# A macaron block with routed experts: fewer results stored ahead of the later fetches, and the last exponentials and gates placed behind the last expert phase

## The chip, the core and the metric

The kernel runs on one core of one Trainium2 chip. Its time is that of one execution on the device in microseconds (us); what is compared is the median of several runs. The engines are PE (matrix products), DVE (VectorE), ACT (ScalarE), POOL (GpSimd) and SP (the queue that issues plain DMAs). All five run their own instruction streams and meet only at semaphores. Indirect DMAs, whose row addresses stand in a tile, are issued by POOL.

## The reference

A block of three parts works on `x` of 4 x 512 tokens with 128 features. Each part normalises its input (layer norm without weights) and adds its result:

```python
x = x + 0.5 * ffn(layernorm(x))
x = x + attn(layernorm(x))          # one head, causal, 4 sequences
x = x + 0.5 * ffn(layernorm(x))     # the same weights again
```

`ffn` is a mixture of 8 experts: a softmax over 8 router logits, the best two experts of a token, their probabilities renormalised to a sum of 1, and for each of the two `gelu(x @ w1[e]) @ w2[e]` with 512 hidden features, weighted and added.

## The kernel before

**Blocks.** The 2048 tokens are 16 tiles of 128, in two groups of 8 tiles. A routing gives every (token, pick) pair a slot, so that the rows of one expert lie together in blocks of 128 rows. Each of the two mixtures has one expert phase over 39 blocks (`SHARED_BLOCKS`). The first 9 of them (`SURE_BLOCKS`) are certain to be filled by group 0 alone, and blocks below 23 (`MAX_BLOCKS`) can hold rows of group 0; the other 30 need the routing of group 1. Neighbouring blocks are handled as packs; the last phase has packs of 1, 2, 3, 3 blocks (the sure ones, numbers 18 to 21), then 1, 2, 3, 4, 4, 4, 4, 3, 2, 2, 1 (numbers 22 to 32). `sure_end(1)` is 22, the first pack that needs the second routing.

**The last expert phase by engine.** POOL fetches the token rows of a block into `xb` with an indirect DMA (`gather_in`, line 435). PE transposes a pack (`turn`, line 1201), DVE copies it to `xT_pack` (`copy_xT`, line 938), PE makes the first product (line 1213), ACT applies gelu (line 513) and copies the next expert's `w1` (line 507), PE makes the second product (line 1227), and DVE copies the result to `y_last` (`copy_y`, line 949). POOL then sends each block's rows to their places in `final_rows` in HBM (`store_final`, line 457). When all rows of a group are back, SP loads them in order (`load_final`, line 342), DVE adds them to `xs` with their gates (`combine`, line 985), and SP writes the output (`store_out`, line 359).

**Order on POOL.** POOL's stream is written out by hand: the fetches of the four sure packs, eight normalisations for group 1, the stores of packs 18 to 20, the 30 later fetches, and the stores of packs 21 to 32:

```python
for n in range(PACKS, sure_end(1) - 1):
    store_final(n)
for n in range(sure_end(1), ALL_PACKS):
    gather_in(n)
for n in range(sure_end(1) - 1, ALL_PACKS):
    store_final(n)
```

A store waits for `y_copied` of its pack. The first later fetch waits for `rows_known`, which DVE raises when the addresses `row_in` of the second routing are written (lines 895 and 897, in `route_last`). That routing runs on DVE and PE beside the sure blocks: picks, slots, one-hot tiles (lines 794 to 805), and a product on PE that turns them into row numbers (line 1187). Group 0 is counted as returned when the blocks below 23 are stored (`returned[0]`), group 1 with the rest.

**The last routing's exponentials and gates.** DVE subtracts each token's largest logit and scales the rest (`scale_shifted(3)`, line 725). ACT's `exp_logits(3)` (line 495) runs inside its expert phase, at step 12 of `beside`, between two gelus. The gates of both groups (`gates`, lines 914 to 923, nine small instructions each) are pieces of the chain `late_gates`, taken one by one beside the expert blocks on DVE from block 9 on. After the phase DVE runs `combine` for group 0 and then for group 1.

Of the kernel before, what the change touches and what calls it, by code (L numbers as in the profile page):

```python
# [45 lines left out]
PACKS, ALL_PACKS = len(SHARED_PACKS), len(PACK_SIZES)  # L46
# [12 lines left out]
def macaron(nc, x, q_w, k_w, v_w, router_w, w1, w2, out):  # L59
    with ExitStack() as ctx:  # L60
# [110 lines left out]
        def h_of(c):  # L171
            return h_ps[(c - PHASE_STARTS[phase_of(c)]) % H_BANKS]
# [82 lines left out]
        RANKS_BESIDE = 5  # L255
        THIRD_ROWS_BESIDE = 4
        THIRD_PIECES = (0, 1, 2, 5, 6)
        LAST_EXP_BESIDE = 12
        FIRST_RANKS_BESIDE = 1
        FIRST_ROWS_BESIDE = 7  # L260
        SECOND_EXP_BESIDE = 18
# [11 lines left out]
        def pack_of(c):  # L273
            return max(n for n in range(ALL_PACKS) if PACK_STARTS[n] <= c)
# [5 lines left out]
        def sure_end(m):  # L280
            return m * PACKS + SURE_PACKS[m]
# [91 lines left out]
        def _(pool):  # L373
# [36 lines left out]
            def normalise_rows(r):  # L410

                g = r % GROUPS
                if r >= 2:
                    pool.wait_ge(xn_stored[g], 16)
                pool.wait_ge(rstd_ready, RSTD_OF_ROWS[r])
                for t in range(GT):
                    n = g * GT + t
                    pool.tensor_scalar(xn[g][:, t, :], xs[:, n, :], moments[:, n, 0:1], rstd[:, n:n + 1],  # L418
                                       ALU.subtract, ALU.mult).then_inc(xn_ready, 1)
# [47 lines left out]
            for n in range(PACKS, sure_end(1)):  # L467
                gather_in(n)
            normalise_rows(3)
            for n in range(PACKS, sure_end(1) - 1):  # L470
                store_final(n)
            for n in range(sure_end(1), ALL_PACKS):
                gather_in(n)
            for n in range(sure_end(1) - 1, ALL_PACKS):
                store_final(n)


# [1 line left out]
        def _(sc):  # L479
            def copy_nT(n, h):  # L480
                g, idx = group_of_norm(n), 2 * n + h
                sc.wait_ge(nT_written, idx + 1)

                nc.scalar.copy(nT[g][:, h, :], nT_ps(n, h)[:]).then_inc(nT_copied, 1)  # L484
# [8 lines left out]
            def exp_logits(r):  # L493
                sc.wait_ge(shifted_ready, r + 1)
                nc.scalar.activation(expd[r % GROUPS][:], shifted[r % GROUPS][:], ACT.Exp).then_inc(expd_ready, 1)
# [3 lines left out]
            def expert_phase(m, beside):  # L499
                first, end = PHASE_STARTS[m], PHASE_STARTS[m + 1]  # L500
                sc.wait_ge(routed, GROUPS * m + 1)
                offset = offset_reader(sc, offset_regs, m)

                def copy_w1(c):
                    if c >= WIDE_BUFS:
                        sc.wait_ge(h_ready, c - WIDE_BUFS + 1)
                    nc.scalar.copy(w1_block[c % WIDE_BUFS][:], w1_sb[:, bass.ds(offset(c), H)]).then_inc(w1_copied, 1)  # L507

                def gelu(c):
                    sc.wait_ge(h_ready, c + 1)  # L510
                    if c >= WIDE_BUFS:
                        sc.wait_ge(y_ready, pack_of(c - WIDE_BUFS) + 1)
                    nc.scalar.activation(act[c % WIDE_BUFS][:], h_of(c)[:], ACT.Gelu).then_inc(act_ready, 1)  # L513

                copy_w1(first)
                copy_w1(first + 1)
                beside(0)
                beside(1)
                copy_w1(first + 2)
                copy_w1(first + 3)  # L520
                late = range(first + SURE_BLOCKS, first + SURE_BLOCKS + H_BANKS) if m else ()
                for c in range(first, end):
                    gelu(c)
                    if c + H_BANKS < end and c + H_BANKS not in late:
                        copy_w1(c + H_BANKS)
                    if m and c == first + SURE_BLOCKS - 1:
                        for ahead in late:
                            copy_w1(ahead)
                    beside(c - first + 2)
# [64 lines left out]
            def route_last(s):  # L594
                if s == TRANSPOSES_BESIDE:
                    copy_nT(NORM_OF_ROUTE[3], 0)
                if s == TRANSPOSES_BESIDE + 1:
                    copy_nT(NORM_OF_ROUTE[3], 1)
                if s == LAST_EXP_BESIDE:
                    exp_logits(3)  # L600

            expert_phase(1, route_last)


        @block.vector
        def _(dve):
# [115 lines left out]
            def scale_shifted(r):  # L722

                g = r % GROUPS
                v.tensor_tensor(shifted[g][:], shifted[g][:], per_tile(rstd[:, g * GT:(g + 1) * GT]),
                                ALU.mult).then_inc(shifted_ready, 1)
                yield True
# [182 lines left out]
            def gates(r):  # L910

                g = r % GROUPS
                dve.wait_ge(expd_ready, r + 1)
                yield from following(v.tensor_reduce(den[:], expd[g][:], AX, ALU.add))
                yield from following(v.reciprocal(prob1[:], den[:]))
                yield from following(v.tensor_tensor(work[:], expd[g][:], picks[g][:, 1, :].rearrange("p (t e) -> p t e", e=E), ALU.mult))
                yield from following(v.tensor_reduce(prob2[:], work[:], AX, ALU.add))
                yield True
                yield from following(v.tensor_tensor(prob2[:], prob2[:], prob1[:], ALU.mult))
                yield from following(v.scalar_tensor_tensor(den[:], prob1[:], TOPK_EPS, prob2[:], ALU.add, ALU.add))  # L920
                yield from following(v.reciprocal(den[:], den[:]))
                yield from following(v.scalar_tensor_tensor(gate[g][:, 0, :], prob1[:], 0.5, den[:], ALU.mult, ALU.mult))
                yield from following(v.scalar_tensor_tensor(gate[g][:, 1, :], prob2[:], 0.5, den[:], ALU.mult, ALU.mult))
                yield True

            def rest(pieces):
                for _ in pieces:
                    pass

            def expert_phase(m, beside, rows_ended=None):  # L930
                first = PHASE_STARTS[m]

                def copy_xT(n):
                    columns = slice(0, len(blocks_of(n)) * P)
                    dve.wait_ge(xT_ready, n + 1)
                    if n >= 2:
                        dve.wait_ge(h_ready, PACK_STARTS[n - 1])
                    v.tensor_copy(xT_pack[n % 2][:, columns], xT_ps[:, columns]).then_inc(xT_copied, 1)  # L938

                def copy_y(n):  # L940
                    size = len(blocks_of(n))
                    here = yb_pack[n % PACK_BUFS][:, 0:size, :]
                    dve.wait_ge(y_ready, n + 1)
                    if n >= PACKS:
                        b = PACK_STARTS[n] - PHASE_STARTS[1]
                        here = y_last[:, b:b + size, :]
                    elif n >= PACK_BUFS:
                        dve.wait_ge(y_stored[n % PACK_BUFS], 16 * packs_until(n - PACK_BUFS, 0))
                    v.tensor_copy(here.rearrange("p j d -> p (j d)"),  # L949
                                  y_ps[n % 2][:, 0:size * D]).then_inc(y_copied, 1)  # L950

                packs = packs_of_phase(m)
                copy_xT(packs[0])
                beside(0)
                beside(1)
                for n, turn_at in first_product_at(m):
                    waits_for_rows = m and n == sure_end(m) - 1
                    for j, c in enumerate(blocks_of(n)):
                        if not m:
                            beside(c - first + 2)  # L960
                        if j == turn_at and n + 1 in packs and not waits_for_rows:
                            copy_xT(n + 1)
                        if m:
                            beside(c - first + 2)
                    if n > packs[0] and not (m and n == sure_end(m)):
                        copy_y(n - 1)
                    if waits_for_rows:
                        rows_ended()
                        copy_y(n)
                        copy_xT(n + 1)  # L970
                copy_y(packs[-1])
# [132 lines left out]
            rest(third_route)  # L1104

            pieces = route_last()
            late_gates = chain(scale_shifted(3), gates(2), gates(3))

            def beside_last(s):
                if s == 0:  # L1110
# [8 lines left out]
                rest(finals_last())  # L1119

            expert_phase(1, beside_last, rows_ended)
            for g in range(GROUPS):
                for q in range(GT // 2):
                    combine(GROUPS + g, pair_of(q))
# [283 lines left out]
```

## Time and profile before

| what | us |
|---|---|
| median of 3 runs | 293.52 (293.24 to 294.48) |
| the profiled execution | 293.4 |
| its span, from the first to the last instruction | 291.6 |
| busy: PE / DVE / ACT / POOL | 222.6 / 148.8 / 125.2 / 165.8 |

In a timeline row the first two numbers are the start, in us from the span's start, and the duration in us; then come the engine, the line, the operation, the tile written and the tile read, and how many instructions the row merges. Brackets hold the idle time of the engine ahead of the row and what ended it; "issue" means that nothing which the profile shows was waited for.

### The profile page before, as it was taken

How to read it: one execution, taken by the hardware profiler on the slowest of the kernel's cores; microseconds unless marked ns; L12 is line 12 of the kernel's file. 1: busy time of each engine (PE TensorE's matmuls, PEld its weight loads, DVE VectorE, ACT ScalarE, POOL GpSimd, SP SyncE). 2: the span in 40 equal slices, each digit the busy share in tenths (PEclk: the TensorE clock that was granted, in tenths of full speed). 3: DMA queues.
4: the chain of work that ended last, by engine and by line, in shares of the span. 5: the costliest groups of instructions: out<-in, count | busy, mean ns of one | idle time of the engine just before them, and what ended most of it. 6: DMA issues, size and time to landing. Idle time of an engine off the chain costs nothing.

```text
span 291.6 us, 5626 instructions
## 1 busy us (share of the span) xinstructions
PE 222.6 (76%) x1839; PEld 205.2 (70%) x1839; DVE 148.8 (51%) x587; ACT 125.2 (43%) x243; POOL 165.8 (57%) x196
## 2 busy tenths in 40 slices
PE   7439899999999986996385769991899999995000
PEld 7438799899899973675153468891889999995000
DVE  5898663314214574789826976785252111215105
ACT  3146527595466411651032257422476655530000
POOL 4446527777547716760710027947777777777730
PEclk9656999999999997998577999998599999999555
DMA  6992213233622321210010001021212241126325
GB/s 191 360 270 105 59 38 89 79 79 102 79 59 74 92 82 36 57 54 0 2 72 1 0 11 54 20 100 38 56 54 54 53 53 55 53 61 212 99 81 171
DMA packets 21787, 23.37 MB, mean 80 GB/s; under 512 B 3240, under 2 KB 16816, under 8 KB 21760
## 3 DMA queue, kind: packets, MB, share of 16 engines
q1 hardware_dynamic: 16832, 12.72, 14.0%
q0 software_dynamic: 4768, 9.77, 13.7%
q10 hardware_dynamic: 160, 0.53, 0.5%
q8 instruction: 16, 0.26, 0.4%
q14 instruction: 11, 0.09, 0.1%
HBM read 14.75 MB, written 8.26 MB: 79 GB/s over the span
## 4 chain that ended last, share of the span: by engine, by line
PE 36%; POOL 22%; issue 19%; DVE 16%; DMA 5%; ACT 1%; POOLq 0%; DVEq 0%; ACTq 0%
PE bank L1213 14%; PE bank L1227 13%; POOL xb L435 10%; POOL final_rows L457 10%; DVE xs L985 3%; PE bank L1201 2%; DMA xb<-xn_rows,row_in 2%; POOL xn L418 2%; DVE at_row L805 2%; PE bank L1166 1%; DVE xT_pack L938 1%; DMA y_rows<-final_rows 1%; PE bank L1149 1%; DVE stats L642 1%; PE bank L1273 1%
## 5 line engine op out<-in xcount | busy, mean ns | idle before, releaser
L435 POOL DMA_INDIRECT xb<-xn_rows,row_in x78 | 74.1, 951 | 60.8 <-issue 48.4
L1213 PE MATMUL bank<-xT_pack,w_block 128*128 128x128 f32 x624 | 84.8, 281 | 5.1 <-DVE xT_pack L938 5.1
L1213 PEld LDWEIGHTS bank<-xT_pack,w_block 128*128 128x128 f32 x624 | 77.4, 196 | 7.5 <-DVE xT_pack L938 7.5
L1227 PE MATMUL bank<-w_sb,act 128*128 x624 | 81.3, 277 | 0.4 <-ACT act L513 0.4
L1227 PEld LDWEIGHTS bank<-w_sb,act 128*128 128x128 f32 x624 | 75.7, 194 | 0.8 <-issue 0.8
L513 ACT ACTIVATE act<-bank 128x512 f32<-128x512 f32 x78 | 46.7, 598 | 62.9 <-PE bank L1213 62.7
L507 ACT COPY w_block<-w_sb 128x512 f32 x78 | 47.1, 614 | 14.3 <-issue 7.5
L457 POOL DMA_INDIRECT final_rows<-y_last,final_row x39 | 38.9, 997 | 14.4 <-issue 11.3
L938 DVE COPY xT_pack<-bank 128x256 f32<-128x256 f32 (+3 forms) x33 | 15.6, 473 | 57.3 <-PE bank L1201 56.8
L446 POOL DMA_INDIRECT y_rows<-slots_out,slot_of x32 | 30.2, 944 | 21.5 <-DMA slots_out<-yb_pack 12.4
L418 POOL TENSOR_SCALAR xn<-xs,moments,rstd 128x128 f32<-128x128 f32 x24 | 19.1, 806 | 17.6 <-DVE rstd L667 17.6
L985 DVE SCALAR_TENSOR_TENSOR xs<-y_rows,gate,xs 128x128 f32<-128x128 f32 x64 | 17.6, 344 | 14.1 <-DMA y_rows<-final_rows 14.1
L1201 PE MATMUL bank<-ident,xb 128*128 128x128 f32 x78 | 14.7, 283 | 8.3 <-DMA xb<-xn_rows,row_in 8.2
L949 DVE COPY y_last<-bank 128x256 f32<-128x256 f32 (+3 forms) x15 | 7.5, 503 | 21.6 <-PE bank L1227 21.5
L949 DVE COPY yb_pack<-bank 128x256 f32<-128x256 f32 (+3 forms) x18 | 7.9, 444 | 16.4 <-PE bank L1227 16.3
L1201 PEld LDWEIGHTS bank<-ident,xb 128*128 128x128 f32 x78 | 9.6, 144 | 9.2 <-DMA xb<-xn_rows,row_in 6.4
L542 ACT ACTIVATE act<-bank,neg_max 128x128 f32<-128x128 f32 (+3 forms) x16 | 8.4, 526 | 16.6 <-DVE neg_max L1017 16.6
L1309 PE MATMUL bank<-act 128*128 128x128 f32 x80 | 12.3, 289 | 3.1 <-ACT act L551 3.1
L484 ACT COPY nT<-bank 128x512 f32<-128x512 f32 x12 | 6.6, 586 | 17.9 <-PE bank L1149 17.9
L642 DVE BATCH_NORM_STATS2 stats<-xs 128x6 f32<-128x128 f32 x48 | 13.1, 280 | 1.5 <-DMA xs<-in_L_attn_x 1.1
L1309 PEld LDWEIGHTS bank<-act 128*128 128x128 f32 x80 | 10.3, 194 | 4.7 <-ACT act L551 4.7
L1289 PE MATMUL bank<-nT,QT 128*128 128x128 f32 (+3 forms) x32 | 12.1, 476 | 0.0
(169 smaller groups left out, 239.7 us busy)
## 6 DMA issues: line engine op xcount, KB each, us to landing
w_sb<-in_L_ffn_w SPq DMA_DIRECT2D x8, 512.0 KB, 8.2
y_rows<-final_rows SPq DMA_DIRECT2D x8, 256.0 KB, 4.0
xn_rows<-xn SPq DMA_DIRECT2D x3, 512.0 KB, 2.6
xb<-xn_rows,row_in POOLq DMA_INDIRECT x78, 2.6
xs<-in_L_attn_x SPq DMA_DIRECT2D x4, 256.0 KB, 3.7
out<-xs SPq DMA_DIRECT2D x8, 128.0 KB, 1.8
slots_out<-yb_pack SPq DMA_DIRECT2D x7, 128.0 KB
slots_out<-yb_pack SPq DMA_DIRECT2D x4, 192.0 KB
```

Of the source, the lines that this page charges most:

```text
L418: pool.tensor_scalar(xn[g][:, t, :], xs[:, n, :], moments[:, n, 0:1], rstd[:, n:n + 1], ALU.subtract, ALU.mult).then_inc(xn_ready, 1)
L435: pool.indirect_dma_start(xb[:, b, :], None, tokens, bass.IndirectOffsetOnAxis(ap=row_in[m][:, b:b + 1], axis=0)).then_inc(x_fetched[n], 16)
L446: pool.indirect_dma_start(y_rows[g][:, t, k, :], None, slots_out[0:(MAX_BLOCKS, SHARED_BLOCKS)[g] * P, :], bass.IndirectOffsetOnAxis(ap=sl ...
L457: pool.indirect_dma_start(final_rows, bass.IndirectOffsetOnAxis(ap=final_row[:, b:b + 1], axis=0), y_last[:, b, :], None).then_inc(returne ...
L507: nc.scalar.copy(w1_block[c % WIDE_BUFS][:], w1_sb[:, bass.ds(offset(c), H)]).then_inc(w1_copied, 1)
L513: nc.scalar.activation(act[c % WIDE_BUFS][:], h_of(c)[:], ACT.Gelu).then_inc(act_ready, 1)
L938: v.tensor_copy(xT_pack[n % 2][:, columns], xT_ps[:, columns]).then_inc(xT_copied, 1)
L985: add = v.scalar_tensor_tensor(tile, y_rows[g][:, t, k, :], gate[g][:, k, t:t + 1], tile, ALU.mult, ALU.add)
L1201: mm = nc.tensor.transpose(xT_ps[:, j * P:(j + 1) * P], xb[:, c - first, :], ident[:])
L1213: mm = nc.tensor.matmul(h_of(c)[:, q * P:(q + 1) * P], w1_block[c % WIDE_BUFS][:, q * P:(q + 1) * P], xT_pack[n % 2][:, j * P:(j + 1) * P] ...
L1227: mm = nc.tensor.matmul(y_ps[n % 2][:, j * D:(j + 1) * D], act[c % WIDE_BUFS][:, q * P:(q + 1) * P], w2_sb[:, bass.ds(at + q * D, D)], sta ...
L1309: mm = nc.tensor.matmul(unit_ps(i, h)[:, 0:D], probs_T[h][:, j * P:(j + 1) * P], V[h][:, j, :], start=(j == 0), stop=(j == i))
```

## The change

On POOL, the stores of only two packs (18 and 19, three blocks) stand ahead of the later fetches; pack 20 with its three blocks is stored behind them. On ACT, `exp_logits(3)` moves from step 12 of the last expert phase to behind that phase. On DVE, `gates(3)` is taken out of the chain beside the blocks and runs behind the phase, ahead of all combines.

```diff
--- before.py
+++ after.py
@@ -255,7 +255,6 @@
         RANKS_BESIDE = 5
         THIRD_ROWS_BESIDE = 4
         THIRD_PIECES = (0, 1, 2, 5, 6)
-        LAST_EXP_BESIDE = 12
         FIRST_RANKS_BESIDE = 1
         FIRST_ROWS_BESIDE = 7
         SECOND_EXP_BESIDE = 18
@@ -467,11 +466,11 @@
             for n in range(PACKS, sure_end(1)):
                 gather_in(n)
             normalise_rows(3)
-            for n in range(PACKS, sure_end(1) - 1):
+            for n in range(PACKS, sure_end(1) - 2):
                 store_final(n)
             for n in range(sure_end(1), ALL_PACKS):
                 gather_in(n)
-            for n in range(sure_end(1) - 1, ALL_PACKS):
+            for n in range(sure_end(1) - 2, ALL_PACKS):
                 store_final(n)
 
 
@@ -596,10 +595,9 @@
                     copy_nT(NORM_OF_ROUTE[3], 0)
                 if s == TRANSPOSES_BESIDE + 1:
                     copy_nT(NORM_OF_ROUTE[3], 1)
-                if s == LAST_EXP_BESIDE:
-                    exp_logits(3)
 
             expert_phase(1, route_last)
+            exp_logits(3)
 
 
         @block.vector
@@ -1104,7 +1102,7 @@
             rest(third_route)
 
             pieces = route_last()
-            late_gates = chain(scale_shifted(3), gates(2), gates(3))
+            late_gates = chain(scale_shifted(3), gates(2))
 
             def beside_last(s):
                 if s == 0:
@@ -1119,6 +1117,7 @@
                 rest(finals_last())
 
             expert_phase(1, beside_last, rows_ended)
+            rest(gates(3))
             for g in range(GROUPS):
                 for q in range(GT // 2):
                     combine(GROUPS + g, pair_of(q))
```

## Rows read from the trace of the kernel before

**Rows 1.** The page: chain that ended last, whole span, by engine

```profile
PE 36%; POOL 22%; issue 19%; DVE 16%; DMA 5%; ACT 1%; POOLq 0%; DVEq 0%; ACTq 0%
```

**Rows 2.** Chain of waits from 190 to 292 us: shares by line, then pieces

```profile
by line: POOL final_rows L457 28.5%; POOL xb L435 27.9%; issue 24.7%; DVE xs L985 3.9%; DMA y_rows<-final_rows 3.1%; DVE at_row L805 2.3%; DMA final_rows<-y_last,final_row 2.2%; POOLq L60 1.1%; DVE y_last L949 0.8%; DVE in_block L794 0.7%; 
...
279.76 2.22 DMA final_rows<-y_last,final_row
...
282.00 3.13 DMA y_rows<-final_rows
```

**Rows 3.** Timeline of POOL, 176 to 204 us

```profile
192.99 0.96 POOL L457 DMA_INDIRECT final_rows<-y_last,final_row  x1 [0.30 <-issue]
196.73 0.96 POOL L457 DMA_INDIRECT final_rows<-y_last,final_row  x1 [2.78 <-DVE y_last L949]
197.99 1.60 POOL L457 DMA_INDIRECT final_rows<-y_last,final_row  x1 [0.30 <-issue]
...
201.16 1.00 POOL L435 DMA_INDIRECT xb<-xn_rows,row_in  x1 [0.30 <-issue]
```

**Rows 4.** Timeline of DVE, 176 to 204 us

```profile
193.14 2.36 DVE L805 TENSOR_TENSOR at_row<-col_no,slot_row 128x1024 f16<-128x1024 f32 x2
195.42 0.55 DVE L949 COPY y_last<-bank 128x384 f32<-128x384 f32 x1
...
197.82 0.17 DVE L897 CAST row_in<-bank 128x16 int32<-128x16 f32 x1
197.90 0.85 DVE L824 TENSOR_TENSOR past_seg<-any_block_no,seg_end 1x690 f32<-1x690 f32 x1
198.79 0.86 DVE L826 TENSOR_REDUCE expert_f<-past_seg 1x30 f32<-1x690 f32 x1
```

**Rows 5.** Timeline of DVE, 40 to 46 us (first expert phase)

```profile
40.12 0.16 DVE L884 CAST row_in<-bank 128x16 int32<-128x16 f32 x1
```

**Rows 6.** Timeline of POOL, first expert phase: the 10th and the 28th fetch

```profile
41.03 0.94 POOL L435 DMA_INDIRECT xb<-xn_rows,row_in  x1 [6.38 <-DVE row_in L884]
...
63.49 0.94 POOL L435 DMA_INDIRECT xb<-xn_rows,row_in  x1 [0.30 <-issue]
```

**Rows 7.** Timeline of POOL, 190 to 292 us: stores behind the fetches

```profile
238.72 0.99 POOL L457 DMA_INDIRECT final_rows<-y_last,final_row  x1 [0.30 <-issue]
...
242.56 0.96 POOL L457 DMA_INDIRECT final_rows<-y_last,final_row  x1 [0.30 <-issue]
...
258.98 0.96 POOL L457 DMA_INDIRECT final_rows<-y_last,final_row  x1 [0.30 <-issue]
260.24 0.96 POOL L457 DMA_INDIRECT final_rows<-y_last,final_row  x1 [0.30 <-DVE y_last L949]
...
269.08 0.97 POOL L457 DMA_INDIRECT final_rows<-y_last,final_row  x1 [0.31 <-issue]
270.36 1.53 POOL L457 DMA_INDIRECT final_rows<-y_last,final_row  x1 [0.30 <-issue]
```

**Rows 8.** Timeline of DVE, 200 to 292 us

```profile
248.16 0.69 DVE L949 COPY y_last<-bank 128x512 f32<-128x512 f32 x1 [3.91 <-PE bank L1227]
...
266.57 0.29 DVE L949 COPY y_last<-bank 128x128 f32<-128x128 f32 x1 [0.47 <-PE bank L1227]
266.78 4.28 DVE L985 SCALAR_TENSOR_TENSOR xs<-y_rows,gate,xs 128x128 f32<-128x128 f32 x16
285.16 4.29 DVE L985 SCALAR_TENSOR_TENSOR xs<-y_rows,gate,xs 128x128 f32<-128x128 f32 x16 [14.11 <-DMA y_rows<-final_rows]
```

**Rows 9.** Timeline of SP, 200 to 292 us

```profile
261.22 1.78 SPq L342 DMA_DIRECT2D y_rows<-final_rows  x4
```

**Rows 10.** Groups by line, 196 to 281 us: count, busy us, mean ns

```profile
L495 ACT ACT_TABLE_LOAD x1 | 1.3, 1283 | 0.0
...
L916 DVE TENSOR_TENSOR work<-expd,picks 128x64 f32<-128x64 f32 x2 | 0.5, 229 | 0.1
...
L495 ACT ACTIVATE expd<-shifted 128x64 f32<-128x64 f32 x1 | 0.3, 257 | 0.0
```

## The prediction, made before the change was built

> **What bounds the kernel now.** I began with the page's chain of waits [rows 1]: PE leads over the whole span, but POOL and issue hold 41% together. Since a chain over the span mixes stages, I asked for the chain of the last 100 us alone [rows 2]. There POOL's stores (`final_rows`) and fetches (`xb`) are 56% and "issue" (mostly the 0.30 us between two of POOL's instructions) another 25%, while no PE line is named. The end runs: last store issued at 279.76, landed 2.22 us later, `y_rows` loaded in 3.13 us, then DVE's sixteen combines and the output stores.
>
> POOL's own timeline around the change [rows 3] shows where this begins. The stores of the first two packs end at 193.95, POOL idles 2.78 us until DVE has copied `y_last` of the third pack, stores its three blocks from 196.73 on, and starts the 30 later fetches at 201.16. From 196.73 to the last store POOL never pauses longer than 0.30 us: 3 stores, 30 fetches, 33 stores. So what counts is the moment at which POOL enters that run, and the number of instructions in it.
>
> DVE's timeline tells what the fetches need [rows 4]: the last write of `row_in` (line 897) ends at 197.82 + 0.17 = 197.99. Before the change it falls inside the third pack's stores, so POOL did useful work while the addresses were being formed. That is the cover which the edit to the order takes away.
>
> **Part 1: three stores go behind the 30 fetches.** Nothing is removed from POOL; it issues the same 66 indirect DMAs. After 193.95 it now waits for `row_in`, known at 197.99. From that write to the first fetch I take the same step of the first expert phase: `row_in` ends at 40.12 + 0.16 = 40.28 [rows 5] and the fetch starts at 41.03 [rows 6], 0.75 us; from the end of the `y_last` copy (195.42 + 0.55 [rows 4]) to the store at 196.73 it is 0.76. So the first fetch starts at 198.74, 2.42 us sooner than 201.16.
>
> The 30 fetches took 238.72 - 201.16 = 37.56 us [rows 3, 7], so the stores behind them now begin at 236.30. There are 36 of them, not 33. One store costs its 0.96 and the gap, measured over 21 steps: (269.08 - 242.56) / 21 = 1.263 us [rows 7]; three more are 3.79 us. The last store therefore starts at 279.76 - 2.42 + 3.79 = 281.13, **1.37 us later**. The same from the other side: POOL enters its run 198.74 - 196.73 = 2.01 us later, and one of the three old stores, at 197.99, took 1.60 instead of 0.96, 0.64 us that I take to stay behind.
>
> That 0.64 is the uncertain term. Only one other transfer in this run is as slow, the store at 270.36 with 1.53 [rows 7]. Bounds: both slow stores turn normal, 1.37 - 0.57 = 0.80; the first comes back at a new place, 2.01. For going: the store at 197.99 begins inside DVE's line 824 (197.90, 0.85 long [rows 4]) and is longer by about the 0.76 that was left of it, and now POOL stands idle there. For coming back: in program order the two are the 85th and the 142nd indirect DMA (39 fetches, 32 gathers, 9 fetches and 3 stores stand ahead of 196.73), which could be something recurring every 57; but the 28th, at 63.49, took an ordinary 0.94 [rows 6]. I take the middle value, 1.37.
>
> A rule of the Trainium skill (SBUF — State Buffer, "Who interferes with whom") bears on this: a VectorE instruction with two SBUF inputs contends with a GpSimd instruction that reads SBUF, and the later one blocks. By that rule line 824 held the store, the 0.64 is gone, and the sum is 1.37. The trace is split: line 805 also has two SBUF inputs and ran from 193.14 to 195.50 over the store at 192.99, which took 0.96 [rows 3, 4]. Without the rule the 0.64 may return, and the sum is 2.01.
>
> The rest of the path is moved, not lengthened: returned rows, load of group 1, its combines and output stores follow the last store by the same steps [rows 2, 8].
>
> What the three stores pass on the way: the return of group 0 counts the blocks below 23, whose last one was the 17th store behind the fetches, at 258.98 [rows 7]; SP loaded at 261.22 [rows 9]. Now it is the 20th, at 236.30 + 19 x 1.263 = 260.30, so that load is issued 1.3 us later. SP has only group 0's outputs behind it before it must wait for group 1 anyway. Cost nothing: DVE idles 14.11 us between the two groups' combines [rows 8].
>
> **What the sooner fetches bring.** PE's first transposition, and with it the later expert blocks, can start up to 2.42 us earlier. That is worth nothing, because the stores lag far behind the results: the store at 260.24 takes a block that DVE had copied by 248.16 + 0.69 = 248.85, 11.4 us before, and the very last one was copied by 266.57 + 0.29, 12.9 us before 279.76 [rows 7, 8]. PE, DVE and ACT finish into POOL's backlog.
>
> **Part 2: the exponentials move.** ACT loses, between two gelus, a table load of 1.28 us and an exponential of 0.26 [rows 10], and I estimate the load back to the gelu table at the same 1.28: 2.8 us out of a phase that has the slack just named, hence nothing. The first load and the exponential now come behind the last gelu, 1.54 us in all, in part beside PE's last products and DVE's last copies.
>
> **Part 3: the gates move.** `gates(3)`, nine DVE instructions, went beside the phase; now they stand between the last `y_last` copy and the combines of both groups. The longest of the nine is line 916 with 0.23 [rows 10]; with the 0.04 that stands between two dependent ones (198.75 to 198.79 [rows 4]), at most 9 x 0.27 = 2.4 us. If no cover at all were left, group 0's combines (from 266.78, 4.28 long [rows 8]) would move by 1.54 + 2.4 = 3.9 us, out of 14.11 us idle. Cost nothing; only group 0's output stores on SP come later, and they too end before group 1's load.
>
> **Sum.** 0 + 1.37 + 0 + 0. The profiled execution took 293.4 us (span 291.6 and 1.8 around it), so 294.8; it lies 0.1 under the median of the three runs, 293.52, against which I forecast **294.9 us**, 0.47% slower. A measurement of this kernel can tell about 0.5% (1.47 us) from no change, and the forecast stands just below that.
>
> **The rivals.**
> *The slow transfer returns* among the fetches or later: +2.01, 295.5 us. For it the spacing of 57, against it the ordinary 28th and the DVE instruction beside the 85th. 30%.
> *Both slow stores go*, because DVE's instructions fall differently beside POOL's: +0.80, 294.3. For it, group 0's combines lie beside the second one and start at another moment; against it, they still lie beside three or four stores. 12%.
> *Faster: the expert phase sets the end.* Then the sooner fetches give 2.4 us back, 291.0, and the table loads perhaps more. The place is the wait of a later store for `y_copied`; it decides from the point at which a pack is copied after POOL has come to it. Against it are the 11.4 and 12.9 us of backlog, which the change makes larger. 4%.
> *Slower: exponential and gates in the open*, +1.4 + 3.9, 298.8. It decides once group 0's combines run into group 1's load, over 14 us later than now. 1%.
> Mishaps that I can't name, all slower, 3%.
>
> **How the numbers follow.** The forecast, with 50%, is 0.1 us under the bound; the runs before lie over a microsecond apart, so I split it 30 within, 20 slower. Within 0.5%: 30 + 12 + 3 of the returning slow transfer = 45%. Slower: 20 + 27 + 1 + 3 = 51%. Faster 4%. The range goes from 294.0 (294.3 less 0.3 for the spread of medians) to 296.0 (295.5 and 0.5), leaving out some 15%.
>
> **What would show it.** Right: POOL idle between its third store and the first later fetch for about 4.8 us, released by `row_in`, the fetch at about 198.7; 36 unbroken stores, the last at about 281.1; group 1's combines at about 286.5; PE's last product earlier than before, and no earlier end. The DVE gates stand behind the last copy with the idle time after group 0 still over 10 us. The 0.64 is settled by looking for stores or fetches of more than 1.5 us and what DVE does beside them. Wrong: a later store released by `y_last`, a first fetch much before 198.7, or stores whose step isn't 1.26.

## The result, and the profile after

The changed kernel takes 297.91 us, the median of 4 runs (297.48 to 299.09), beside 293.38 us for the kernel before in the same set of runs (also 4 runs); the ratio is 1.0155 with a 95% interval from 1.0115 to 1.0196. Here and below a ratio leaves out single runs that lay over 1.5% above the fastest of their kernel, and is not simply the quotient of the two medians. The forecast was 294.9, 0.47% slower, and the range ended at 296.0. The direction was forecast, the size is about three times the forecast and outside the range.

The profiled execution took 297.76 us with a span of 296.0, 4.4 us more than the span before. First POOL's timeline of the changed kernel around the place of the change:

```profile
194.27 0.96 POOL L456 DMA_INDIRECT final_rows<-y_last,final_row  x1 [0.30 <-issue]
200.83 0.99 POOL L434 DMA_INDIRECT xb<-xn_rows,row_in  x1 [5.60 <-DVE row_in L895]
```

This answers to [rows 3]. The third store ends at 195.23, and POOL waits 5.60 us for `row_in`. The wait was forecast, at 4.8 us. The reason stands in DVE's timeline of the same kernel:

```profile
199.89 0.16 DVE L895 CAST row_in<-bank 128x16 int32<-128x16 f32 x1
199.97 0.85 DVE L822 TENSOR_TENSOR past_seg<-any_block_no,seg_end 1x690 f32<-1x690 f32 x1
```

The last write of `row_in` ends at 200.05, not at 197.99 [rows 4]: 2.06 us late, in a part of the program that the change does not touch. From there to the first fetch it is 0.78 us, where 0.75 was taken from the first phase. Then POOL's later stores:

```profile
238.34 1.00 POOL L456 DMA_INDIRECT final_rows<-y_last,final_row  x1 [0.30 <-issue]
...
259.85 0.96 POOL L456 DMA_INDIRECT final_rows<-y_last,final_row  x1 [0.30 <-DVE y_last L947]
...
268.69 1.02 POOL L456 DMA_INDIRECT final_rows<-y_last,final_row  x1 [0.30 <-issue]
270.02 1.01 POOL L456 DMA_INDIRECT final_rows<-y_last,final_row  x1 [0.31 <-issue]
271.33 2.32 POOL L456 DMA_INDIRECT final_rows<-y_last,final_row  x1 [0.30 <-issue]
273.95 0.96 POOL L456 DMA_INDIRECT final_rows<-y_last,final_row  x1 [0.30 <-issue]
...
284.04 0.96 POOL L456 DMA_INDIRECT final_rows<-y_last,final_row  x1 [0.30 <-issue]
```

The 30 fetches took 238.34 - 200.83 = 37.51 us, and an ordinary store with its gap 1.26, both as before [rows 3, 7]. One store, at 271.33, took 2.32 us. What DVE did meanwhile, in its timeline of the changed kernel:

```profile
240.40 0.69 DVE L947 COPY y_last<-bank 128x512 f32<-128x512 f32 x1 [3.78 <-PE bank L1226]
...
266.29 0.29 DVE L947 COPY y_last<-bank 128x128 f32<-128x128 f32 x1 [0.47 <-PE bank L1226]
266.50 0.21 DVE L912 TENSOR_REDUCE den<-expd 128x8 f32<-128x64 f32 x1
...
268.32 0.17 DVE L921 SCALAR_TENSOR_TENSOR gate<-prob,den 128x8 f32<-128x8 f32 x1
268.53 4.29 DVE L983 SCALAR_TENSOR_TENSOR xs<-y_rows,gate,xs 128x128 f32<-128x128 f32 x16
289.47 4.35 DVE L983 SCALAR_TENSOR_TENSOR xs<-y_rows,gate,xs 128x128 f32<-128x128 f32 x16 [16.66 <-DMA y_rows<-final_rows]
```

Group 0's combines run from 268.53 to 272.82, and the slow store ends at 273.65, 0.83 us behind them. Before, the combines ended at 271.06 and the slow store at 271.89 [rows 7, 8]: 0.83 again. The first slow store of before, at 197.99, ended at 199.59, 0.84 behind line 824 [rows 3, 4]. The late gates stand where they were expected, 2.0 us between the last copy and the combines, with 16.66 us idle behind.

So the 4.4 us of the span are: 2.06 from the later `row_in`; 1.43 from the reordering, seen from `row_in` and with both holds beside the combines taken out (82.63 - 81.20, table below), where 1.37 was forecast; 0.79 from the longer hold (2.32 - 1.53); and 0.12 behind the last store (296.0 - 284.04 beside 291.6 - 279.76).

One trap stands on the page of the changed kernel, in its chain by engine:

```profile
PE 58%; DVE 14%; issue 12%; POOL 9%; DMA 5%; POOLq 0%; ACT 0%; DVEq 0%; ACTq 0%
```

After [rows 1] this looks as if the bound had moved from POOL to PE. It has not: the chain leaves POOL at the store of 259.85, put down to `y_last`. That is the 18th store behind the fetches and belongs to pack 26, whose copy had ended at 241.09, and POOL stood idle for its ordinary 0.30 us. The copy that the chain names ended at 259.59 and is that of pack 29, whose first store is only the 29th: the wait of a later pack was put down to the store that came next.

### The profile page after: what moved, and what is told of

It is laid out like the page before. It is cut to its first block, busy times and chain, and to the rows that moved or that the text cites. A ratio compares the mean times of both kernels' runs of the same rounds, so it can differ in the third digit from the quotient of the medians.

```text
span 296.0 us, 5625 instructions
## 1 busy us (share of the span) xinstructions
PE 224.7 (76%) x1839; PEld 207.8 (70%) x1839; DVE 148.0 (50%) x587; ACT 123.9 (42%) x242; POOL 165.9 (56%) x196
## 4 chain that ended last, share of the span: by engine, by line
PE 58%; DVE 14%; issue 12%; POOL 9%; DMA 5%; POOLq 0%; ACT 0%; DVEq 0%; ACTq 0%
PE bank L1212 24%; PE bank L1226 23%; POOL final_rows L456 6%; PE bank L1200 3%; DVE xs L983 3%; DMA xb<-xn_rows,row_in 3%; POOL xn L417 2%; POOL xb L434 1%; PE bank L1165 1%; DVE xT_pack L936 1%; DMA y_rows<-final_rows 1%; PE bank L1148 1%; DVE stats L640 1%; PE bank L1272 1%; PE bank L1328 1%
## 5 line engine op out<-in xcount | busy, mean ns | idle before, releaser
L1212 PE MATMUL bank<-xT_pack,w_block 128*128 128x128 f32 x624 | 86.5, 285 | 5.1 <-DVE xT_pack L936 5.1
L1212 PEld LDWEIGHTS bank<-xT_pack,w_block 128*128 128x128 f32 x624 | 79.1, 200 | 7.6 <-DVE xT_pack L936 7.6
```

The costliest lines, as they stand in the source:

```text
L1212: mm = nc.tensor.matmul(h_of(c)[:, q * P:(q + 1) * P], w1_block[c % WIDE_BUFS][:, q * P:(q + 1) * P], xT_pack[n % 2][:, j * P:(j + 1) * P] ...
```

## The experiments

Every median is compared with that of the kernel before in the same set of runs: 295.13 us for the first four kernels, 294.46 for the next four, 294.75 for the last four. These have 29 to 35 runs, and a single run of the kernel before lay anywhere between 292.1 and 298.2.

### Both kernels profiled a second time

No edit. Of the kernel before was expected:

> The kernel before, unchanged, profiled a second time. Theory (chance of the clock): the fall of the granted PE clock to half in the stage from 181 to 184.5 us, which the profile after shows and the profile before does not, comes and goes from execution to execution; then row_in of the second routing is written anywhere between 198 and 200 us in either kernel, and the time is 293.4 within 0.5%. Rival (the change brings it): row_in is written at 198.0 within 0.3 us again, with the clock full from 175 to 190 us.

Measured: 295.53 us against 295.13, ratio 1.0014 (0.9981 to 1.0046); `row_in` ended at 201.46, the profiled execution took 298.17 us. The median and `row_in` both lie beyond what was expected, 293.4 within 0.5% and 198 to 200 us. Of the changed kernel:

> The changed kernel, unchanged, profiled a second time. Chance of the clock: in this profile row_in may be written near 198 instead of 200.05, and the profiled execution is then about 2 us shorter than the first one; the median stays over that of before by 1.4 (POOL enters its run 2.0 us later, one slow store of 0.64 gone) to 2.9 us (a longer slow store beside group 0's combines). Rival (the change brings it): row_in again at 200.0 within 0.3, and 4.3 to 4.6 us over before.

Measured: 297.93 against 295.13, 2.80 us more, ratio 1.0102 (1.0053 to 1.0151, 6 runs); `row_in` ended at 199.28 and two stores beside the combines took 1.10 and 3.11. The median difference is inside the expected 1.4 to 2.9 us; the profiled execution took 297.66 us, no shorter than the first one, since its stores were held longer. So the unchanged kernel can be 3.5 us late at `row_in`, later than the changed one in either profile. The place of the loss was not always the one named: the clock was full from 181 to 184.5 in both of these profiles. Windows of the kernel before, first execution (columns: stretch, length, busy us and instructions of PE, its weight loads, DVE, ACT, POOL, granted clock, DMA share, GB/s):

```profile
20.00:36.00 16.00, 12.76 (x127) 11.51 (x128) 12.26 (x50) 9.92 (x19) 8.81 (x9) 0.77 0.27 90
181.00:184.50 3.50, 2.80 (x25) 2.56 (x24) 1.97 (x7) 2.08 (x4) 2.85 (x5) 1.00 0.16 50
```

The same of its second profile:

```profile
20.00:36.00 16.00, 13.44 (x112) 12.73 (x113) 11.29 (x47) 8.55 (x18) 8.78 (x9) 0.55 0.27 94
```

And of the changed kernel, first profile:

```profile
20.00:36.00 16.00, 13.19 (x122) 12.11 (x122) 11.75 (x48) 9.55 (x20) 8.78 (x9) 0.66 0.29 96
181.00:184.50 3.50, 3.50 (x18) 3.50 (x18) 0.89 (x4) 1.23 (x3) 2.86 (x4) 0.52 0.17 50
```

At 0.52 PE was at its lower level of 1.2 GHz almost throughout, at 1.00 at 2.4 GHz; at 0.52 it issued 18 products in 3.5 busy us, at 1.00 25 in 2.8. In the 5 us ahead PE was busy 4.81 us in the one profile and 4.87 in the other, so what it did there does not tell the two apart.

What the fall of the clock costs can be read from a point of POOL's stream, the start of the eight normalisations for group 1, at which the first two profiles are 0.37 us apart, as at the fetch some 5 us ahead of it (178.94 and 179.31). It stands here first in the kernel before, then in the changed one, then in the kernel of the old order with group 0's combines by tile (further below):

```profile
183.66 6.26 POOL L418 TENSOR_SCALAR xn<-xs,moments,rstd 128x128 f32<-128x128 f32 x8
```

```profile
184.03 6.26 POOL L417 TENSOR_SCALAR xn<-xs,moments,rstd 128x128 f32<-128x128 f32 x8
```

```profile
182.48 6.27 POOL L418 TENSOR_SCALAR xn<-xs,moments,rstd 128x128 f32<-128x128 f32 x8
```

From there to the end of `row_in` it is 14.33 us in the first, 16.02 in the second and 16.00 in the third. The third has the old order, and its clock fell too:

```profile
180.00:183.50 3.50, 3.44 (x18) 3.20 (x17) 0.45 (x2) 1.26 (x3) 2.91 (x4) 0.59 0.20 56
```

Over all fourteen profiles of this document the distance is 14.3 to 14.5 us in nine and 16.0 to 16.2 in five, and the clock fell around 181 us in these five alone. Two of the five have the old order, three the new one. So of the 2.06 us between the first two profiles 1.69 come with the fall of the clock there, and 0.37 were there ahead of it; neither needs the change. In the second profile of the kernel before the delay is of another place: its tenth fetch of the first phase starts at 43.49, not at 41.03 [rows 6], behind the stretch from 20 to 36 us in which its clock was 0.55.

### Each half of the change alone

The order alone:

```diff
-            for n in range(PACKS, sure_end(1) - 1):
+            for n in range(PACKS, sure_end(1) - 2):
                 store_final(n)
...
-            for n in range(sure_end(1) - 1, ALL_PACKS):
+            for n in range(sure_end(1) - 2, ALL_PACKS):
```

> Only the third pack's stores go behind the fetches; exponentials and gates stay beside the phase. POOL theory: the whole cost of the change is here, so the time equals that of the changed kernel within 0.7 us, with the last store 35 steps behind the first store after the fetches, and one slow store beside group 0's combines. Rival (the moved exponentials and gates cost): the time is nearer to that of before, by 2 us or more under the changed kernel.

Measured: 296.86 against 295.13, ratio 1.0045 (1.0014 to 1.0076), 1.07 us under the changed kernel. Exponentials and gates alone (the rest of the change's diff):

> Only exponentials and gates move behind the phase; three packs are stored ahead as before. POOL theory: no change, within 0.7 us of before, since DVE idles some 14 us behind group 0's combines and the stores lag 11 us behind the results. Rival (the moved work costs): 2 us or more over before.

Measured: 294.61 against 295.13, ratio 0.9971 (0.9943 to 0.9999). The order alone fell short of the changed kernel by more than the 0.7 us allowed, and by less than the rival's 2 us. Still the order alone costs time clear of the scatter, and the moved work alone costs nothing that shows; whether the two together cost more than the order alone is left open here.

### The combines of group 0 left out, in both orders

```diff
-            for g in range(GROUPS):
-                for q in range(GT // 2):
-                    combine(GROUPS + g, pair_of(q))
+            for t in range(GT):
+                dve.wait_ge(final_loaded[0][t // 2], 16)
+                v.reciprocal(row_inv[:, t:t + 1], row_sum[:, t:t + 1]).then_inc(combined, 1)
+            for q in range(GT // 2):
+                combine(GROUPS + 1, pair_of(q))
```

> Order of before; the last phase's combine of group 0 is left out, so its half of the output lacks the second mixture, and eight small one-input DVE instructions stand in its place. Lock theory (a store that meets DVE's run of two-input combines is held until 0.83 us after the run's last end): no store behind the fetches takes over 1.1 us; the store beside line 824 still takes 1.60 to 1.65; from the end of the row_in write to the start of the last store 81.2 to 81.3 us, and the time falls by about 1.3 us against before. Rival (the slow store recurs with a count of transfers): a store of 1.5 us or more is still there.

> The changed kernel, its combine of group 0 left out in the same way. Lock theory: no transfer over 1.1 us anywhere behind row_in; from row_in to the last store 82.5 to 82.6 us, 1.3 us over before without that combine, which is the 2.0 us of idle POOL less the 0.65 of the store beside line 824; the medians of the two differ by about 1.3 us. Rival (the changed order or the late gates cost more than that): over 2 us between the two.

Measured: 293.18 and 295.57 against 294.46, ratios 0.9963 (0.9934 to 0.9991) and 1.0053 (1.0018 to 1.0088). No store behind the fetches was slow in either, and the old order became 1.28 us faster, as expected. But the two differ by 2.39 us, not 1.3, which was the sign of the rival. Part of the reason is in POOL's timeline of the old order without that combine, where the store beside line 824 was expected to take 1.60 to 1.65 again:

```profile
198.86 0.96 POOL L457 DMA_INDIRECT final_rows<-y_last,final_row  x1 [0.30 <-issue]
```

and DVE's of the same kernel:

```profile
198.89 0.87 DVE L824 TENSOR_TENSOR past_seg<-any_block_no,seg_end 1x690 f32<-1x690 f32 x1
```

Here the store began 0.03 us before line 824 and was not held. In the second profile of the unchanged kernel it began 0.06 us behind it and was (POOL, then DVE):

```profile
201.43 1.64 POOL L457 DMA_INDIRECT final_rows<-y_last,final_row  x1 [0.31 <-issue]
```

```profile
201.37 0.86 DVE L824 TENSOR_TENSOR past_seg<-any_block_no,seg_end 1x690 f32<-1x690 f32 x1
```

A tenth of a microsecond decides over 0.65 us. Where the store gets in first, the change has no held store to spare and costs the whole idle time: 82.55 - 80.36 = 2.19 us from `row_in` to the last store, of the 2.39 between the medians.

In that kernel of the old order the next store began at 200.12, inside line 826 (199.80 to 200.66), which has one input, and took an ordinary 0.95. So it is not any DVE instruction that holds a store.

### More two-input work on DVE beside the stores

```diff
+            for h in range(2):
+                for t in range(GT):
+                    v.scalar_tensor_tensor(xa[h][:, t, :], y_rows[0][:, t, h, :], gate[0][:, h, t:t + 1],
+                                           xa[h][:, t, :], ALU.mult, ALU.add)
```

These stand behind group 0's combines, in the old order.

> Order of before, whole computation; sixteen more two-input DVE instructions of the same shape, into a tile no longer read, follow group 0's combine without a wait. Lock theory: the held store ends 0.83 us after the end of the doubled run, so it takes up to 4.3 us longer than before and the time rises by 2 to 4.3 us. Rival (the slow store has nothing to do with DVE): the slow store keeps its 1.5 to 2.6 us and the time stays.

Measured: 299.59 against 294.46, ratio 1.0183 (1.0129 to 1.0237). POOL's timeline, then DVE's:

```profile
268.17 1.02 POOL L457 DMA_INDIRECT final_rows<-y_last,final_row  x1 [0.30 <-issue]
269.50 6.79 POOL L457 DMA_INDIRECT final_rows<-y_last,final_row  x1 [0.30 <-issue]
276.59 0.96 POOL L457 DMA_INDIRECT final_rows<-y_last,final_row  x1 [0.30 <-issue]
```

```profile
266.97 4.28 DVE L985 SCALAR_TENSOR_TENSOR xs<-y_rows,gate,xs 128x128 f32<-128x128 f32 x16
271.16 4.29 DVE L1126 SCALAR_TENSOR_TENSOR xa<-y_rows,gate,xa 128x128 f32<-128x128 f32 x16
```

The doubled run ends at 275.45 and the store at 276.29, 0.84 us behind it. The hold is set by the end of DVE's run, and by nothing that counts transfers. The median rose by 5.13 us, beyond the expected 2 to 4.3, though its interval (3.8 to 7.0) takes in 4.3. In this profile the held store began 2.5 us into the combines, in the first profile of the kernel before 3.6 us, which leaves that much more to wait.

### Gaps between the combines

All combines of the last phase tile by tile, so that a tile's second product waits for its first and DVE stands idle for about 0.04 us between the two:

```diff
-                for q in range(GT // 2):
-                    combine(GROUPS + g, pair_of(q))
+                for t in range(GT):
+                    combine(GROUPS + g, range(t, t + 1))
```

> Order of before, whole computation; the last combines go one tile at a time, so each second product waits for the first of its tile and DVE leaves a short gap between any two. Lock theory with a release at every gap: stores are held for one instruction at most, no store behind the fetches over 1.3 us, 81.3 to 81.6 us from row_in to the last store, time about 1 us under before. Rival (the gap is too short for POOL to get in): a store of 1.5 to 3 us as before; the combines get longer and the time does not fall.

Measured: 294.51 against 294.46, ratio 1.0004 (0.9978 to 1.0031), not the expected 1 us less. No store behind the fetches took over 1.00 us, but the combines of group 1, at the very end, became 5.29 us long instead of 4.29 [rows 8], which gave it back. So only group 0 by tile, group 1 by pairs, in all four combinations of the change's halves:

> Order of before, whole computation; group 0's combine goes tile by tile (with short gaps in which POOL gets its reads in), group 1's by pairs as before. Lock theory: no store behind the fetches over 1.3 us, and unlike the kernel with all combines by tile nothing is lost at the end, so the time is 1.0 to 1.3 us under before; from row_in to the last store 80.4 to 80.6 us, or 81.2 where the store beside line 824 is held. Rival (the gap was luck): a store of 1.5 us or more beside group 0's combine, time as before.

> The changed kernel with the same edit to the combines. Theory (the change is worth POOL's 2.0 us of idle, less 0.65 only where the old order had its store held beside line 824; the rest of the first difference was the longer hold beside the combines and the clock upstream): 82.5 to 82.6 us from row_in to the last store, and a median 1.3 to 2.2 us over the same edit in the order of before. Rival (something else in the change costs): 2.8 us or more.

> Only the order of the stores changed, with the same edit to the combines. Theory: equal to the changed kernel with that edit within 0.7 us, 82.5 to 82.6 us from row_in to the last store. Rival (late gates cost on top): over 0.7 us under it.

> Only exponentials and gates moved, with the same edit to the combines. Theory: equal to the order of before with that edit within 0.7 us, and so also about 1 us under before. Rival (the moved work is worth something): 0.9 us or more under it.

Measured, 12 runs each against 294.75: old order 294.04 (0.9972, 0.9942 to 1.0002); whole change 295.70 (1.0035, 1.0004 to 1.0066); order alone 295.61 (1.0039, 1.0006 to 1.0073); gates alone 294.65 (1.0000, 0.9965 to 1.0034). POOL's stores beside group 0's combines in the first of them, and the combines in DVE's timeline:

```profile
267.11 1.00 POOL L457 DMA_INDIRECT final_rows<-y_last,final_row  x1 [0.30 <-issue]
268.42 0.99 POOL L457 DMA_INDIRECT final_rows<-y_last,final_row  x1 [0.30 <-issue]
269.71 1.00 POOL L457 DMA_INDIRECT final_rows<-y_last,final_row  x1 [0.30 <-issue]
271.02 0.99 POOL L457 DMA_INDIRECT final_rows<-y_last,final_row  x1 [0.30 <-issue]
```

```profile
266.29 5.28 DVE L985 SCALAR_TENSOR_TENSOR xs<-y_rows,gate,xs 128x128 f32<-128x128 f32 x16
```

With the holds out of the way the change costs 295.70 - 294.04 = 1.66 us, and the order alone 1.57; the gates alone are 0.61 over the old order, inside the scatter of about a microsecond. The old order with this edit was expected 1.0 to 1.3 us under the kernel before and came 0.7 under, with an interval that just includes no change; with the late gates as well it came only 0.1 under, inside the scatter. It beats the changed kernel clearly, the kernel before not surely. From `row_in` to the last store the old order took 80.16 (80.4 to 80.6 expected) and the two kernels of the new order 82.76 and 82.79 (82.5 to 82.6 expected).

### All profiles side by side

Worked out from the timelines: the end of the last `row_in` write; from it to the start of the last store; how far over its ordinary 0.96 a store was held beside line 824, and stores of 1.01 and more beside group 0's combines.

| kernel | packs ahead | row_in | to last store | held at 824 | held at combines |
|---|---|---|---|---|---|
| before | 3 | 197.99 | 81.77 | 0.64 | 0.57 |
| before, again | 3 | 201.46 | 83.07 | 0.68 | 1.79 |
| gates alone | 3 | 199.16 | 82.88 | 0.69 | 1.61 |
| before, no combine | 3 | 198.98 | 80.36 | 0 | 0 |
| before, by tile | 3 | 198.97 | 80.49 | 0 | 0 |
| before, doubled combines | 3 | 197.92 | 86.24 | 0 | 5.89 |
| before, group 0 by tile | 3 | 198.48 | 80.16 | 0.19 | 0 |
| gates, group 0 by tile | 3 | 200.94 | 80.02 | 0.19 | 0 |
| changed | 2 | 200.05 | 83.99 | 0 | 1.47 |
| changed, again | 2 | 199.28 | 84.86 | 0 | 2.29 |
| order alone | 2 | 198.66 | 83.75 | 0 | 1.17 |
| changed, no combine | 2 | 199.26 | 82.55 | 0 | 0 |
| changed, group 0 by tile | 2 | 199.12 | 82.76 | 0 | 0 |
| order, group 0 by tile | 2 | 200.00 | 82.79 | 0 | 0 |

In the row of the changed kernel 0.11 of the 1.47 lies in the two stores of 1.02 and 1.01; the sum above left them with the reordering. The column of `row_in` has no order in it: 197.92 to 201.46 with three packs, 198.66 to 200.05 with two. The next column, less the two behind it, has: 79.8 to 80.6 with three, 82.5 to 82.8 with two.

The two lowest of the first kind, the old order and the gates with group 0 by tile, are among the five profiles in which the clock fell around 181 us. In them POOL began the third pack's stores 2.07 us ahead of the end of `row_in`; in the other six with three packs it was 1.26 to 1.42. What the old order gets done in that wait is what the change gives up, so on the path the change costs 2.6 us against the old order by tile, 2.2 without the combine, and 1.3 where the store at line 824 was held.

## Why the prediction was right or wrong

- **POOL as the bound, and its idle time: right.** From its first later fetch on POOL runs without a pause in every profile, and the change makes it enter that run later, by the forecast 2.0 us against most profiles of the old order, and by 2.8 against the two in which the clock fell. Forecast from `row_in` to the last store was 81.77 + 1.37 = 83.14, or 82.57 without the 0.57 beside the combines; the two-pack kernels without holds show 82.5 to 82.8.
- **The 0.64 us: right where it applies.** It was taken to go, since line 824 would meet an idle POOL, and it went in all six two-pack profiles. That two-input work on DVE holds the store is now shown: all twelve stores of 1.15 us and more ended 0.83 to 0.84 us behind the end of such work, none behind the fetches was slow without the combines, and the doubled run gave 6.79. This is the rule cited in the prediction, from the Trainium skill, SBUF — State Buffer, "Who interferes with whom": a two-input VectorE instruction contends with a GpSimd instruction that reads SBUF, and whichever issues first wins. Beside line 824 the trace agrees, with 0.03 us ahead not held and 0.06 behind held; the store at 192.99, which the prediction counted against the rule, had begun 0.15 us ahead of line 805 [rows 3, 4]. Beside the combines it agrees only in part: stores that began inside the run went through in 0.97 to 1.13 us, and the one that was held waited for the whole run and not for one instruction. The rival of a slow transfer every 57 is refuted: in the changed kernel the slow one was the 140th, and without the combines there was none. But whether the old order pays the 0.64 hangs on 0.1 us: three of eight profiles had it whole, two had 0.19 of it, three none.
- **The second slow store: the step that failed within the path.** "Bounds: both slow stores turn normal ... the first comes back at a new place" let the 0.57 go or stay. That it could grow was left out: a held store waits for the end of the whole run of sixteen combines, so it can cost much of their 4.29 us, and 0.57 to 2.29 were measured; between the first two profiles it cost 0.79 us. The holds of both orders overlap (0.57 to 1.79 with three packs, 1.17 to 2.29 with two), and whether the change makes them longer on average stays open.
- **The sum against one profiled execution: the step that failed most.** "So 294.8" took `row_in` at 197.99 as given, and the range allowed 0.3 to 0.5 us for the spread of medians. The same instructions wrote it up to 3.5 us later. The profile before is the second earliest of the fourteen in the table. 2.06 of the 4.4 us between the profiled executions are this and not the change, 1.69 of them from the clock's fall around 181 us. For the medians the record shows only that the kernel before was low in the first set: 293.38 of 4 runs, 294.46 to 295.13 later, while the changed kernel stood at 297.91 and 297.93. Whether that was chance or the chip on which the set ran is not shown.
- **Exponentials and gates: right, as far as the scatter lets it be told.** No cost alone (ratios 0.9971 and 1.0000), and 16.66 us of idle time behind group 0's combines.
- **The sooner fetches bring nothing: right.** The backlog grew: the first store of the next pack, the 21st behind the fetches, takes a block copied some 15 us before.

What the change is worth, then: 1.3 to 2.6 us in the order of the stores, read from `row_in` to the last store between profiles with the same combines and less the holds beside them; the medians of the order alone rose by 1.73 and, with group 0 by tile, 1.57 us. The 4.5 us of the first comparison hold that, in the profiled pair a longer hold, and a kernel before whose few runs were low; with more runs the ratio was 1.0102 whole and 1.0045 for the order alone. These intervals overlap, and the difference between them is not explained.

## What to carry to other kernels

Reorder work on a saturated queue only after asking what the queue does while the next input is being formed: work that fills that wait is free, and behind it costs its full price. Give a run of two-input VectorE work beside a stream of indirect DMAs short gaps, where it is off the path: tile by tile cost the combines 1.0 us and spared the stores up to 2.3. And before a sum is made against one profiled execution, ask how much the same code scatters upstream of the change, from several runs.

## What the runs showed of the hardware that was not expected

A store that loses against DVE is not let in between back-to-back instructions but waits for the end of the run: 6.79 us beside 32 instructions. Some stores that begin inside such a run are not held (0.97 to 1.13 us) and a later one is; what picks it was not found. Gaps of about 0.04 us between every other pair of instructions were enough to let POOL in, at 0.99 to 1.00 us a store. And over the same instructions the granted clock fell to about half around 181 us in five profiles of fourteen, whatever the order of the stores, which cost 1.5 to 1.9 us each time; PE was as busy ahead of it where it fell (4.81 of 5 us) as where it did not (4.87).
